# Splitting a matrix into bf16 parts: from GpSimd to ScalarE and TensorE

### What does this kernel compute?

```
dt = softplus(dt_r @ dt_w + dt_b)
def step(h, inp):
    u_t, dt_t, B_t, C_t = inp
    h = jnp.exp(dt_t[..., None] * A) * h + (dt_t * u_t)[..., None] * B_t[:, None, :]
    y_t = jnp.einsum('bds,bs->bd', h, C_t)
    return (h, y_t)
```

### What does the change do?

The four GpSimd operations of the split go. ScalarE casts b_cols to the high part; TensorE forms b_cols minus the high part in a quarter of a PSUM bank (an identity matmul, then one with the negated identity that accumulates); ScalarE casts that to the middle part; TensorE subtracts the middle part in place; ScalarE casts the rest to the lower part. For the next scan, ScalarE has the high cast at slot 8, ahead of the sigmoid, the middle cast between Exp and Ln, and the lower cast at the end of slot 9; TensorE has its subtractions at slots 9 and 10.

```diff
+                def high_part(m):
+
+                    act.wait_ge(ph.b_cols, 16 * (m.n + 1))
+                    wait(act, ph.parts_out, 16 * m.n)
+                    nc.scalar.activation(b_parts[:, 0, :], b_cols[:], ACT.Copy).then_inc(ph.b_split, 1)
+
+                def lower_part(m, k):
+
+                    act.wait_ge(ph.b_less, 2 * m.n + k)
+                    nc.scalar.activation(b_parts[:, k, :], qbank[:, 0:P], ACT.Copy).then_inc(ph.b_split, 1)
+
                 def log_parts(m, s, current):

                     if s == 8:
+                        if current is not None:
+                            high_part(m)
                         act.preload_act_table_set(SIGMOID)
...
                         act.wait_ge(ph.ex, m.n + 1)
+                        if current is not None:
+                            lower_part(m, 1)
                         nc.scalar.activation(logs[:], logs[:], ACT.Ln, bias=one_c).then_inc(ph.ln, 1)
...
-                            log_parts(q + 1, s, q if left > 0 else None)
+                            log_parts(q + 1, s, q)
+                            if s == 9:
+                                lower_part(q + 1, 2)
...
+                def less_high(m):
+
+                    pe.wait_ge(ph.b_cols, 16 * (m.n + 1))
+                    pe.wait_ge(ph.pre_ev, U_EV * (m.n + 1))
+                    nc.tensor.matmul(qbank[:, 0:P], ident[:], b_cols[:], start=True, stop=False)
+                    pe.wait_ge(ph.b_split, 3 * m.n + 1)
+                    nc.tensor.matmul(qbank[:, 0:P], minus_ident[:], b_parts[:, 0, :], start=False, stop=True).then_inc(ph.b_less, 1)
+
+                def less_middle(m):
+
+                    pe.wait_ge(ph.b_split, 3 * m.n + 2)
+                    nc.tensor.matmul(qbank[:, 0:P], minus_ident[:], b_parts[:, 1, :], start=False, stop=True,
+                                     skip_group_check=True).then_inc(ph.b_less, 1)
...
+                        if left > 0 and s == 9:
+                            less_high(q + 1)
+                        if left > 0 and s == 10:
+                            less_middle(q + 1)
...
-                        if left > 0 and s == split_slot:
-                            split(q + 1)
```

More of the change, by code:

```diff
@@ L129, in carry_wait @@
     eng.sem_inc(passed, 1)
-N_CONSTS = 6
-POOL_LINKS = 2
+N_CONSTS = 7
 OWNS = (8, 12)
@@ L173, in build @@
         select = sb("select", [P, NS, P], BF16)
+        minus_ident = sb("minus_ident", [P, P], BF16)
         mean_c = sb("mean_c", [P, C])
@@ L241, in build @@
             b_cols = sb("b_cols", [P, P], to=st)
-            b_rest = sb("b_rest", [P, P], to=st)
             b_parts = sb("b_parts", [P, 3, P], BF16, to=st)
@@ L334, in __init__ @@
                 self.bcx, self.bc_rows, self.b_cols, self.parts_out = of("bcx"), of("bc_rows"), of("b_cols"), of("parts_out")
-                self.b_split, self.bcp = of("b_split"), of("bcp")
+                self.b_split, self.b_less, self.bcp = of("b_split"), of("b_less"), of("bcp")
                 self.c_in = [of(f"c_in{p}") for p in range(4)]
@@ L344, in __init__ @@
                 self.skipped, self.res = of("skipped"), of("res")
-                self.prod, self.yz, self.chain = of("prod"), of("yz"), of("chain")
+                self.prod, self.yz = of("prod"), of("yz")
         ph = Scans()
@@ L447, in load_b_cols @@
                 carry_wait(sp, passed)
-                wait(sp, ph.chain, POOL_LINKS * m.n)
+                wait(sp, ph.b_less, 2 * m.n)
                 sp.dma_start(b_cols[:], bc_dram[m.par][0:NS, :].rearrange("n (g t) -> (n g) t", t=P)).then_inc(ph.b_cols, 16)
             def store_parts(m):
-                sp.wait_ge(ph.b_split, m.n + 1)
+                sp.wait_ge(ph.b_split, 3 * (m.n + 1))
                 sp.dma_start(parts_dram[m.par].rearrange("(k n) (g t) -> (n g) k t", k=3, t=P), b_parts[:]).then_inc(ph.parts_out, 16)
@@ L589, in _ @@
                                          pattern=[[-1, P]], channel_multiplier=1))
+            nc.gpsimd.tensor_scalar(minus_ident[:], ident[:], -1.0, None, ALU.mult).then_inc(consts, 1)
             for start in (0, NS, 2 * NS):
@@ L624, in scan_part @@
             def scan_part():
-                per = POOL_LINKS
                 for p in range(2):
@@ L630, in scan_part @@
                 pool.wait_ge(ph.pads, 4)
-                def link(m, j, ins):
-                    ins.then_inc(ph.chain, 1)
-                    pool.wait_ge(ph.chain, per * m.n + j + 1)
                 def product(q, s):
@@ L655, in own_input @@
                     nc.gpsimd.tensor_tensor(own_in[:], dtu[q.par][:], b_row[:], ALU.mult).then_inc(ph.own_b, 1)
[L657 to L666, removed]
                 def step(m):
@@ L706, in scan_part @@
                 in_slot = 6
-                split_slot = 9
                 dt_slot, step_slot = 11, 12
@@ L711, in body @@
                     if first:
-                        split(q)
                         step(q)
@@ L950, in body @@
                         decay_all(q)
+                        high_part(q)
+                        lower_part(q, 1)
+                        lower_part(q, 2)
                     after, scaled = q + -1, q + 2
@@ L1144, in before @@
                         wait(pe, ph.post_ev, posts(m + -2))
+                        wait(pe, ph.b_split, 3 * m.n)
                         if m.m1:
@@ L1216, in mid_vars @@
                     pe.wait_ge(mid_sq, b + 1)
+                    pe.wait_ge(ph.b_split, 3 * (q + 2).n)
                     pe.wait_ge(ph.pre_ev, U_EV * (q + 2).n)
@@ L1223, in body @@
                             before(q, s, False)
+                        less_high(q)
+                        less_middle(q)
                         spread_b(q, 0)
```

### What did one profiled run look like?

The page is one execution under the profiler, slowest core; times in us unless marked ns, Lnnn a source line. Parts: engine busy times, 40 slices in busy tenths (PEclk is TensorE's granted clock), DMA queues, the critical chain, the costliest instruction groups (busy, mean ns, idle before and its releaser), DMA issues.

```text
span 3955.9 us, 38768 instructions
## 1 busy us (share of the span) xinstructions
PE 3467.3 (88%) x9107; PEld 1335.9 (34%) x9264; DVE 3664.2 (93%) x2518; ACT 2411.1 (61%) x2532; POOL 3371.5 (85%) x1738
## 2 busy tenths in 40 slices
PE   4889988898888898998988999889898888987888
PEld 2333333333333333333333333333333333332222
DVE  4999999999999999999999999999999999995556
ACT  3444444454676667766666766667766667754665
POOL 4999999999999999999999999999999999991000
PEclk9999999999999999999999999999999999998999
DMA  5556566556555655655656666656666656652322
GB/s 172 197 201 202 197 201 208 190 191 201 186 193 188 203 194 202 206 199 199 205 195 201 203 200 200 203 195 201 201 204 197 203 199 197 202 191 99 115 97 95
DMA packets 268649, 745.07 MB, mean 188 GB/s; under 512 B 58048, under 2 KB 76224, under 8 KB 268448
## 3 DMA queue, kind: packets, MB, share of 16 engines
q1 hardware_dynamic: 268576, 744.22, 56.9%
HBM read 687.79 MB, written 22.74 MB: 180 GB/s over the span
## 4 chain that ended last, share of the span: by engine, by line
PE 35%; POOL 27%; issue 17%; DVE 8%; ACT 7%; DMA 4%; SPq 2%; POOLq 1%; ACTq 0%; DVEq 0%
PE psum L1108 21%; POOL prod L643 15%; PE psum L1128 5%; PE psum L1096 3%; DVE hst L1413 3%; POOL dtu L680 3%; POOL y L685 3%; DVE psum L1400 2%; POOL dt L673 2%; DMA b_cols<-bc_rows 2%; PE psum L1312 2%; DMA bc_rows<-rows 2%; ACT dA L791 2%; PE psum L1301 1%; POOL b_parts L664 1%
## 5 line engine op out<-in xcount | busy, mean ns | idle before, releaser
L643 POOL TENSOR_TENSOR prod<-hst,c_sb 128x1024 f32<-128x1024 f32 x1024 | 2391.2, 2354 | 117.8 <-PE psum L1108 101.1
L1108 PE MATMUL psum<-prod,ident 128*128 128x512 f32 x4096 | 2013.0, 615 | 242.3 <-POOL prod L643 239.9
L1413 DVE TENSOR_TENSOR_SCAN hst<-dA,psum 128x1024 f32<-128x1024 f32 x896 | 2048.4, 2286 | 28.9
L1108 PEld LDWEIGHTS psum<-prod,ident 128*128 128x128 f32 x4096 | 748.7, 192 | 1112.3 <-issue 552.9
L1400 DVE TENSOR_TENSOR psum<-dtu,psum 128x1024 f32<-128x1024 f32 x896 | 1083.2, 1209 | 39.2 <-PE psum L1096 33.2
L791 ACT ACTIVATE dA<-dt,wpost 128x1024 f32<-128x1024 f32 x672 | 754.1, 1144 | 213.4 <-DVE hst L1413 168.5
L1096 PE MATMUL psum<-bcp,select 128*128 128x512 bf16 x1635 | 508.8, 385 | 139.5 <-DVE hst L1413 116.3
L1128 PE MATMUL psum<-xin,wpre 128*128 128x512 f32 (+1 forms) x960 | 395.1, 615 | 19.9 <-DMA xin<-R 12.3
L1096 PEld LDWEIGHTS psum<-bcp,select 128*128 128x128 bf16 x1792 | 153.1, 99 | 716.8 <-issue 427.8
L835 ACT ACTIVATE raw<-psum 128x512 f32<-128x512 f32 x128 | 69.5, 595 | 387.4 <-PE psum L1128 387.4
L655 POOL TENSOR_TENSOR own_in<-dtu,b_row 128x1024 f32<-128x1024 f32 x128 | 302.7, 2365 | 0.6 <-DMA b_row<-bc_rows 0.4
(11 more groups left out here) (159 smaller groups left out, 2653.7 us busy)
## 6 DMA issues: line engine op xcount, KB each, us to landing
c_sb<-bc_rows SPq DMA_DIRECT2D x1024, 512.0 KB, 4.0
b_row<-bc_rows SPq DMA_DIRECT2D x128, 512.0 KB, 4.9
gbc<-gate_rows SPq DMA_DIRECT2D x64, 512.0 KB, 7.6
xin<-stage SPq DMA_DIRECT2D x192, 128.0 KB, 3.5
wpre<-wall_dram_m SPq DMA_DIRECT2D x48, 322.0 KB, 5.2
xin<-R SPq DMA_DIRECT2D x64, 128.0 KB, 3.8
bc_rows<-rows SPq DMA_DIRECT2D x64, 128.0 KB, 4.1
wpre<-wall_dram_m SPq DMA_DIRECT2D x16, 386.0 KB, 4.5
```

Source lines behind the costliest of these rows:

```text
L643: nc.gpsimd.tensor_tensor(prod[g_par(s)][:], hst[s % 4][:], c_sb[s % 4][:], ALU.mult).then_inc(ph.prod, 1)
L1108: i = nc.tensor.matmul(ypsum[:, h, :], ident[:], prod[g_par(s)][:, h * HL:(h + 1) * HL], start=(s == 0), stop=(s == NS - 1))
L1413: nc.vector.tensor_tensor_scan(hst[s % 4][:], dA[s % 4 if q.m1 else q.par][:], bbc_flat[g_par(s)], 0.0, ALU.mult, ALU.add).then_inc(ph.sca ...
```

### How fast was the old version?

| what | before |
|---|---|
| median of 3 runs | 3963.67 us (3961.84 to 3963.87) |
| the profiled execution | 3957.71 us |
| its span | 3955.9 us |
| VectorE (DVE) busy | 3664.2 us, 93% |
| TensorE (PE) busy | 3467.3 us, 88% |
| GpSimd (POOL) busy | 3371.5 us, 85% |
| ScalarE (ACT) busy | 2411.1 us, 61% |
| GpSimd's four split operations (L663 to L666), 64 times each | 139.4 us together |

### What happened to the run time?

Slower: a run takes 12.0% more time than it did.

The changed kernel takes 4438.53 us (median of 4 runs, 4435.27 to 4440.26) against 3963.77 us (4 runs): 475 us more, a ratio of 1.1197 with a 95% interval of 1.1177 to 1.1216.

What follows compares the result with a forecast made beforehand. The prediction took VectorE to set the pace in the 64 scans, with ScalarE's in-order wait as the price. It summed 3964 + 397 - 15 to about 4346 us, range 4270 to 4420.

Steps and rivals of the forecast that it cites:

- the main path: ScalarE's new cast at slot 8 waits for b_cols, Ln ends near 2061.3, and VectorE stands still for about 7 us.
- The step that failed: TensorE also waits in order for the parts, but inside the same stall; its new matmuls are small; no time added.
- VectorE is the bound, so GpSimd's relief can give little: In the 64 scans VectorE is busy 3337.6 of 3400 us; lighter GpSimd can return only 62 us, less than 2%.
- ScalarE's in-order wait for the load is the price: Cast at slot 8 delays ScalarE's 7.0 us sequence from 2046.2 to near 2053.8; 397 us over 63 scans.
- the earlier load: GpSimd's product 7 releases the b_cols load through the sync queue; less loaded GpSimd brings it perhaps 0.7 us earlier.
- 6.3 us per scan: Average VectorE stall taken per scan; 63 times that is 397 us.
- The discount: In the first 16 scans ScalarE's sequence holds no decay and is 1.2 us shorter.
- About 15 us of VectorE's old waits vanish: About 15 us of VectorE's present waits disappear, set against the 397 us.

### Why was the prediction wrong?

The main cause of the measured 475 us: the load of B's columns (b_cols) lands about 3 us after an issue that comes late in the scan, and the change made two engines that work through their programs in order wait for it, ahead of work that VectorE needs in the same scan. ScalarE stands idle 529 us in 63 scans before its new cast, and the decays and the Ln of the softplus behind it come late; TensorE's matmul that spreads a row of B over the partitions (the spreading matmul) comes late behind its new subtraction. VectorE, which sets the pace, then waits 498 us instead of 74 us before its input product and before the step that combines the softplus (the combining step). A smaller part, 45 us, is that the combining step itself became slower, beside a GpSimd product. The proof: with one wait for that load on ScalarE and no operation moved, the old kernel took 4341 us; with the same wait on TensorE alone, 4250 us; with casts and subtractions kept but placed behind the urgent work, 4049 us; and with GpSimd's product kept off the combining step as well, 3952 us.

The prediction had the main path right. The step that failed is the one that set TensorE's wait at nothing, and with it the sum left the combining step at its old length; the stall per scan was also taken too short.

Point by point:

- *VectorE is the bound, so GpSimd's relief can give little.* Right. GpSimd became 114 us less busy and nothing came back; even with casts and subtractions late and GpSimd's product kept off the combining step the gain was 0.2% (3951.7 us against 3960.1 us).
- *ScalarE's in-order wait for the load is the price, 397 us of new waits of VectorE, 382 us net.* Right in mechanism. With that wait alone put into the old kernel, VectorE's waits before the two steps grew by 396.6 us and the time by 380 us. That run has neither the casts nor the earlier load that the forecast also counted, so the close agreement is in part luck. In one scan of the changed kernel ScalarE waited 7.07 us for the load; the forecast had its sequence start 7.6 us later, less 0.7 us for an earlier load. The Trainium skill, in "PSUM — Partial Sum Buffer", section "Engine vs sequencer instructions", calls the queues of ScalarE, VectorE and GpSimd strict FIFO; the trace agrees, with a sigmoid whose input had been ready since 2249.1 not begun until 2258.8.
- *6.3 us per scan, because the first 16 scans, whose ScalarE sequence is shorter, lose 1.2 us less.* Mis-sized. By the forecast's own terms (7.1 us less 0.7 us, and 1.2 us less in 16 of 63 scans) it is 6.1 us; measured are 424.6 us, 6.7 us in each of 63 scans. The discount is what did not come: VectorE waits 303 us in 44 of the later scans (1200 to 3900 us of the span), 6.9 us each, and 115.1 us in 15 of the first 16 (100 to 1050 us), 7.7 us each. TensorE is not the reason: with ScalarE's wait alone the same 15 scans also lost 111.8 us, 7.5 us each, and 44 later ones 286.4 us, 6.5 us each. For the last five of the first 16 the old kernel issues the load at most 0.8 us ahead of the combining step, against 3.3 us in the scan that the forecast read; with ScalarE's wait alone these five lost 8.6 to 10.9 us each, the eleven ahead of them 6.2 to 7.2 us. Why those eleven showed no discount stays open.
- *TensorE waits too, but inside the same stall, so it adds nothing.* This is the step that failed. For VectorE's own waiting it held: in all 64 scans VectorE waited for ScalarE's Ln right before the combining step, 0.2 us at the least, so the stall ended with ScalarE's sequence, also in the 26 scans in which the product before that step had waited for the spreading matmul. But TensorE's sums came late too, and GpSimd's products wait for them: in 47 scans a product that had waited for such a sum was in flight when the combining step began. With ScalarE's wait alone this happened in none of the 64. The last point gives the price. The two waits also hide each other: TensorE's wait alone costs 289 us, and with ScalarE's casts moved away the kernel still took 4295 us, with 395 us of VectorE's waits all on the spreading matmul. A kernel with TensorE's subtractions late and ScalarE's casts where the change has them was not run, so TensorE's part in the changed kernel is read from the trace and not isolated.
- *About 15 us of VectorE's old waits vanish.* No gain is left: the 424.6 us are net of what vanished.
- *Missing from the sum: the combining step grew.* It was 97.9 us in all before and 142.8 us after, 45 us that were not forecast. The prediction treated work that leaves GpSimd as relief for VectorE. But this step of VectorE reads both its inputs from SBUF, and a GpSimd operation running at that moment holds it up: in the changed kernel it took 2.28 to 3.27 us in the 47 scans in which a product was in flight at its start, and 1.23 us in the other 17. In most scans of the old kernel the small split stood there; now a 2.36 us product does. With the wait for the load taken out of the way of both engines the step rose to 3.14 us on average, and with GpSimd kept quiet beside it, it fell to 1.41 us and the kernel from 4049 to 3952 us. The Trainium skill, in "SBUF — State Buffer", section "SBUF: two separate sides", says that a VectorE operation with two SBUF inputs and a GpSimd operation that reads SBUF share a port pair as an exclusive lock, held by whichever began first for its whole instruction. The traces agree both ways: with casts and subtractions late, 1.09 us of a 2.96 us step lay behind the product's end, and in the old kernel the split's subtraction took 1.28 us beside the step, against 0.43 us at its shortest. They also agree with the Trainium skill, "SBUF — State Buffer", section "Who interferes with whom", that a VectorE operation with at most one SBUF input, outside the 2-port performance modes, is spared: VectorE's product with one input in PSUM kept 1.21 us in every run.

The arithmetic: forecast 397 - 15 = 382 us; measured by the spans 477.5 us. Of the 95 us missing, 27.6 are the larger wait (424.6 against 397), 15 the gain that did not come, 45 the combining step, and 8 lie elsewhere.

### What carries over to other kernels?

When an operation moves to another engine, list what stands behind it in that engine's program and when its input lands; here a 0.3 us cast that waited 8.4 us for a DMA on average (529 us in 63 scans) held up everything behind it, and 6.7 us of that per scan reached VectorE. Check every engine that gets such a wait: here, with ScalarE's wait out of the way, TensorE's came last in every scan. And before taking a small GpSimd operation away, see which VectorE operation with two SBUF inputs ran beside it, and what will run there instead.

### What did the runs show of the hardware?

TensorE ran slower right behind its new wait for the load. In one scan of the changed kernel, in windows around that wait (the columns are start:end, length, busy PE, PEld, DVE, ACT, POOL, then the granted clock, DMA share, GB/s):

```profile
2252.00:2257.00 5.00, 0.84 (x2) 0.01 (x1) 4.96 (x3) 0.00 (x0) 5.00 (x3) 1.00 0.92 284
2257.00:2258.00 1.00, 0.71 (x4) 0.54 (x4) 0.12 (x1) 0.79 (x2) 0.71 (x1) 0.59 0.50 180
2258.00:2259.00 1.00, 1.00 (x3) 0.49 (x2) 0.00 (x0) 0.99 (x2) 0.00 (x0) 0.50 0.21 82
2259.00:2260.00 1.00, 1.00 (x3) 0.01 (x1) 0.00 (x0) 0.98 (x2) 0.00 (x0) 0.50 1.15 360
2260.00:2261.00 1.00, 1.00 (x5) 0.29 (x4) 0.00 (x0) 1.00 (x1) 0.00 (x0) 0.70 0.22 82
2261.00:2262.00 1.00, 0.84 (x4) 0.49 (x4) 0.00 (x0) 0.99 (x2) 0.00 (x0) 1.00 0.01 4
```

After 4.45 us of waiting the granted clock stood at 0.50, the 1.2 GHz level, for about 3 us. The output projection that runs between TensorE's new subtraction and the matmul that spreads a row of B (L1202 and L1204) took 3.4 us there (2257.99 to 2261.35), against 2.0 us at full clock in the kernel before (2049.22 to 2051.25). So the spreading matmul came some 1.3 us later than the load alone explains. In this scan VectorE did not feel it directly, since its input product waited for a decay of ScalarE. How much of the 475 us this makes was not isolated.
